# Edge tiles of 127 edges in place of 128 in a graph layer with gathered node rows

## The edit

A tile holds 127 edges. 206250 edges then fill 1625 tiles in place of 1612; the program works in quads, of which there are 407 in place of 403, so it issues 1628 gathers in place of 1612, each of 127 rows, and the loop has 102 turns with the last in place of 101. The added turn is a loop of one turn behind the blocks of four on ScalarE, VectorE and TensorE; GpSimd's and SyncE's loops run once more. The edge features of eight tiles are 128 x 1016 elements in place of 128 x 1024, and a quad is 508 edges. Instructions on a tile's partitions cover 127 of them; the one-hot matrix is still made on 128.

```diff
-TE = 128
+TE = 127
 TPG = 8
 QUAD = 4 * TE
...
-    NBLK = IT // 4
+    NBLK = (IT - 1) // 4
     PER = 2 * P
     EARLY = NBLK - 2
     assert GE == TPG * TE and D == 2 * P and NT == 2 * NPAIR + 1 and NQ == 13
-    assert IT == 4 * NBLK + 1 and KQ == 4 * (IT - 1) + 3 and G == 2 * IT and NTILE == 16 * IT
+    assert IT == 4 * NBLK + 2 and KQ == 4 * (IT - 1) + 3 and G == 2 * IT and NTILE == 16 * IT
...
                 act.dma_start(rows_of(out, 2 * b - 4, 2), out_sb[:]).then_inc(out_stored, 16)
+            seeds(4 * NBLK, IT - 1)
             act.wait_ge(flag_ready, 1)
...
             with dve.Fori(3, NBLK) as b:
                 block_of_iterations(b)
+            edge_iterations(4 * NBLK, IT - 1)
             dve.wait_ge(flag_ready, 1)
...
                 edge_iterations(b * 4 + 2, b * 4 + 4)
+            edge_iterations(4 * NBLK, IT - 1)
             flag = pe.value_load(far_flag[0:1, 0:1], min_val=0, max_val=N)
```

## The program it belongs to

```python
# x [6250, 256], src and dst [206250] (dst sorted), edge_attr_128 [206250, 128], all fp32 or int32
h = jnp.maximum(_layernorm(x, axis=-1), 0.0)
node_t = h @ W_node + b_node                   # [6250, 256]
edge_t = edge_attr_128 @ W_edge + b_edge       # [206250, 256]
messages = node_t[src] * edge_t
aggregated = jax.ops.segment_sum(messages, dst, num_segments=6250)
x = x + (aggregated @ W_out + b_out)
```

## Baseline

| what | before |
| --- | --- |
| median of 3 runs | 2132.93 us (2132.65 to 2133.44) |
| the profiled execution's own time | 2136.74 us |
| its span | 2134.9 us |
| GpSimd busy | 1549.1 us (73%), 1625 instructions, 1612 of them gathers |
| TensorE busy | 1711.7 us (80%) |
| VectorE busy | 910.7 us (43%) |
| ScalarE busy | 530.5 us (25%) |
| mean granted TensorE clock | 0.940 |
| the chain that ended last, by engine | POOL 43%, issue 27%, DMA 18%, DVE 5% |

### Profiler output for the unedited kernel

The page is one execution under the profiler, slowest core; times in us unless marked ns, Lnnn a source line. Parts: engine busy times, 40 slices in busy tenths (PEclk is TensorE's granted clock), DMA queues, the critical chain, the costliest instruction groups (busy, mean ns, idle before and its releaser), DMA issues.

```text
span 2134.9 us, 36423 instructions
## 1 busy us (share of the span) xinstructions
PE 1711.7 (80%) x10171; PEld 1493.3 (70%) x10171; DVE 910.7 (43%) x2030; ACT 530.5 (25%) x920; POOL 1549.1 (73%) x1625
## 2 busy tenths in 40 slices
PE   5788788788788788788778887887887888877887
PEld 4677677677677677677667776776776777766776
DVE  3543444444434434444444444444444444444443
ACT  4422222222222222222222222222222222222221
POOL 3177777777777777777777777777777777777775
PEclk9999999999999999999999999999999999999998
DMA  7255455555555555545555555555555555545453
GB/s 247 93 161 157 154 163 159 159 162 161 159 160 162 157 160 162 159 154 168 158 154 168 157 155 169 157 156 168 157 157 166 157 158 158 168 154 163 159 160 116
DMA packets 123610, 340.05 MB, mean 159 GB/s; under 512 B 30196, under 2 KB 44360, under 8 KB 123592
## 3 DMA queue, kind: packets, MB, share of 16 engines
q0 software_dynamic: 77376, 211.39, 34.7%
q1 hardware_dynamic: 39960, 122.42, 15.8%
q10 hardware_dynamic: 6256, 6.03, 0.8%
HBM read 326.92 MB, written 12.80 MB: 159 GB/s over the span
## 4 chain that ended last, share of the span: by engine, by line
POOL 43%; issue 27%; DMA 18%; DVE 5%; DVEq 3%; PE 2%; SPq 1%; POOLq 1%; ACT 0%; ACTq 0%
POOL gathered L278 43%; DMA gathered<-node_table,src_stage 17%; DVE msg L474 3%; DVEq L479 1%; PE ps_E L622 1%; DMA node_table<-msg 1%; PE ps_A L662 0%; DVE stat L387 0%; POOLq L283 0%; SPq L191 0%; DVE src_stage L486 0%; PE ps_E L648 0%; DVEq L473 0%; DVE aggT L482 0%; SPq L208 0%
## 5 line engine op out<-in xcount | busy, mean ns | idle before, releaser
L278 POOL DMA_INDIRECT gathered<-node_table,src_stage x1612 | 1531.2, 950 | 566.3 <-issue 441.4
L662 PEld LDWEIGHTS ps_A<-sel,msg 128*128 128x128 f32 x6448 | 882.5, 203 | 535.8 <-issue 443.4
L662 PE MATMUL ps_A<-sel,msg 128*128 128x80 f32 x6448 | 899.5, 286 | 385.5 <-DVE msg L474 384.6
L474 DVE TENSOR_TENSOR msg<-ps_E,gathered 128x512 f32<-128x512 f32 x806 | 554.1, 688 | 981.1 <-DMA gathered<-node_table,src_stage 949.2
L648 PE MATMUL ps_E<-we_sb,e_sb 128*128 128x256 f32 x3224 | 918.2, 410 | 0.0
L344 ACT COPY ps_E<-bias 128x512 f32<-128x512 f32 x802 | 472.9, 590 | 1532.7 <-DVE msg L474 1532.7
L648 PEld LDWEIGHTS ps_E<-we_sb,e_sb 128*128 128x128 f32 x3224 | 587.7, 202 | 51.5 <-issue 0.5
L461 DVE TENSOR_TENSOR sel<-ps_I,rel 128x320 f32<-128x320 f32 x403 | 194.3, 482 | 34.3 <-ACT aT_sb L358 33.5
L482 DVE TENSOR_TENSOR aggT<-aggT,ps_A 128x160 f32 x403 | 129.7, 322 | 149.6 <-issue 105.6
L622 PE MATMUL ps_E<-wn_sb,hT_sb 128*128 128x256 f32 x196 | 49.8, 400 | 16.3 <-DVE msg L410 9.7
L622 PEld LDWEIGHTS ps_E<-wn_sb,hT_sb 128*128 128x128 f32 x196 | 37.2, 200 | 22.9 <-issue 9.9
(11 more groups left out here) (50 smaller groups left out, 71.1 us busy)
## 6 DMA issues: line engine op xcount, KB each, us to landing
e_sb<-in_edge SPq DMA_DIRECT2D x202, 512.0 KB
gathered<-node_table,src_stage POOLq DMA_INDIRECT x1612
x_sb<-in_x SPq DMA_DIRECT2D x12, 512.0 KB, 10.7
node_table<-msg SPq DMA_DIRECT2D x24, 256.0 KB, 2.1
out<-out_sb ACTq DMA_DIRECT2D x23, 256.0 KB, 2.8
dst_i<-in_dst SPq DMA_DIRECT2D x1, 808.0 KB, 10.3
src_all<-in_src SPq DMA_DIRECT2D x1, 808.0 KB, 13.2
wn_sb<-in_w_node SPq DMA_DIRECT2D x1, 256.0 KB, 4.2
```

Source lines behind the costliest of these rows:

```text
L278: pool.indirect_dma_start(out=gathered[0:TE, s, j, :], out_offset=None, in_=node_table, in_offset=bass.IndirectOffsetOnAxis(ap=src_stage[0 ...
L474: nc.vector.tensor_tensor(msg[0:TE, q, :, :], ps_E[q][0:TE], gathered[0:TE, s, 2 * q:2 * q + 2, :], ALU.mult).then_inc(msg_ready, 1)
L662: last = nc.tensor.matmul(ps_A[u % 2][:, h, 0:WIN], msg[0:TE, j % 4, t, h * P:(h + 1) * P], sel[0:TE, u % 2, 2 * r + t, :], start=(r == 0 ...
```

## On the chip

The edit cost 132.6% of the run time.

The changed kernel takes 4960.07 us (4957.74 to 4963.27, 4 runs) against 2132.79 us (2132.46 to 2133.44, 4 runs): 2.3256 times the time before, 95% interval 2.3216 to 2.3297. Its profiled execution has a span of 4955.9 us, 2821.0 us more.

A forecast was written before the change was run, and what follows sets the result against it. The prediction took GpSimd's back-to-back gathers to bound the kernel: 2132.9 us plus 16 added gathers at 1.253 us (20.0 us), with nothing back from the missing row, gives 2153 us, range 2140 to 2200.

The forecast's parts named there:

- The bottleneck: In the loop GpSimd issues gathers back to back, 1.253 us each; other engines have slack, so their number sets the end.
- the price of one gather: GpSimd's instruction for each gather, taken as fixed at 0.95 us; if wholly proportional to rows, 7.4 ns less.
- The rival: Gathers' landing: 127 rows through one DMA engine, 22.1 us a turn in place of 20.05, about 2360 us; chance 0.15.
- the ring of eight gathers: In the loop, eight gathers, landing, multiplication and staging of the next indices: 22.1 us a turn in place of 20.05.
- the rival's own sum: Per loop turn: 10.0 + 3.2 - 0.46 + 7.35 + 2.0 = 22.1 us, some 210 us in all; chance 0.15.
- The rest of the sum: In the loop, 16 added gathers cost 20.0 us; the added turn's other work, smaller edge loads and products have slack.

## Review

### Why the prediction was wrong

**The bottleneck was named rightly.** It was said that GpSimd's row of gathers sets the end, at one gather per 1.253 us. After the change it still does: 4148.9 us of its 4955.9 us are gathers, with gaps of 0.30 us between most of them.

**The step that failed is the price of one gather.** The prediction took the 0.95 us that GpSimd spends on one gather as fixed, with at most 7.4 ns to be won from the missing row. Measured, a gather of 127 rows keeps GpSimd busy for 2.548 us, 1.60 us more, which is 2603 us over 1628 gathers. This is the main cause. With 128 rows fetched again and all else of the change kept, the kernel took 2156.12 us; with 127 rows fetched in the kernel before, and nothing else changed but that the places are set to zero once, it took 4919.28 us.

**Why one row fewer costs more.** 128 rows are shared by 16 DMA engines, eight each; 127 has no divisor up to 16 but 1, so one engine carries all. All 16 engines get as many descriptors as that one: the gather queue has 528 packets a gather in place of 48, 480 of them of 12 or 16 bytes. GpSimd's time goes by this length: 947 ns with eight rows on the busiest engine (128 rows), 1669 ns with 61 (122 rows), 2548 ns with 127, some 13.4 ns a row. The sharing is inferred from the packets, whose counts the rule gives exactly at 128, 127, 122 and 120 rows, and whose times fit: the first gather's data packets run one behind the other with 127 rows, and all 32 start within 0.61 us with 128. It isn't that GpSimd waits for the slower transfer: the first data packet starts 0.73 us behind the end of the first gather's instruction, and in the loop the instruction stays at 2544 to 2553 ns while the landing varies by 2.6 us. The Trainium skill (DMA: Bandwidth & Descriptors, the section on why a DMA increments its semaphore by 16 and not by 1) has the engine count as the largest number up to 16 that divides the slowest dimension of both sides of the copy, 1 for 127 partitions; the packets of these gathers agree for the gathered side (with the table's 6250 rows as the other, 128 rows would go over 2 engines, and the packets show 16).

**The rival was named, at 0.15, and priced on the wrong term.** It had 127 rows go through one engine, and counted only the longer landing, round the ring of eight gathers: about 2360 us. That landing grows was right: VectorE's multiplication starts 8.8 us (median) behind the end of the last gather that it needs, in place of 2.0 us, so 6.8 us more, where the rival had 7.35 - 0.46 = 6.9. But the landing hardly bounds the kernel. GpSimd's own time for each gather does, and that price was left at 0.95 us in the rival too.

Two smaller points. The rival started from 3.2 us between instruction and multiplication, which is a misreading: it was taken from the gather of 1203.03 us, but the multiplication of 1207.21 us needs four gathers, of which this is the last:

```profile
1204.28 0.95 POOL L278 DMA_INDIRECT gathered<-node_table,src_stage  x1 [0.30 <-issue]
```

It ends at 1205.23 us, so the way is 2.0 us, and with that the rival's own sum gives about 2240 us. Then, against the rule on engines the prediction held an exception: the Trainium skill (DMA: Bandwidth & Descriptors, the same section) has some direct software copies go over 16 engines whatever their rows. A gather is an indirect DMA, and the packets show no such sharing at 127 or 122 rows. The kernel before could not settle it, since 128 rows go over 16 engines either way.

**The rest of the sum held.** The 16 added gathers were put at 20.0 us, the only cost that the prediction counted. With 128 rows fetched in the changed kernel, where they are all that is left, the kernel was 22.4 us slower (1.0107 times, 1.009 to 1.0124). The added turn's code, the edge loads of 4064 bytes a partition and the matmuls on 127 rows or columns cost nothing that shows.

**A smaller term that nobody forecast: 195 us of idle time before gathers.** It is about 1 us about once in eight gathers, and the kernel with 128 rows has none of it. With the edge loads cut to an eighth of their bytes it is gone and the time falls to 4766.16 us. With 127 rows a gather doesn't start until the one four before it has landed: each of the 219 late ones starts 0.56 us behind that landing. The edge loads delay the landing, from 7.7 to 8.6 us (medians) behind the end of the instruction, and that is enough to be late; presumably they share the one engine that carries the gather, which no record names. About 5 of the 195 us are the ordinary gaps of the 16 added gathers.

The account by spans: 2603 us by the longer instruction, 15 us by the busy time of 16 more gathers, 195 us by idle time before gathers, together 2813 of 2821 us; 8 us are not assigned.

**What didn't matter.** TensorE's granted clock fell from 0.94 to 0.68, as its busy share went from 80% to 52%, and a matmul of the sums took 393 ns in place of 286. It waits for the rows all the same: nothing of the 2821 us needs it. The 128-row run has its clock back at 0.94 with no edit on TensorE.

### What to carry to other kernels

Choose the rows of an indirect DMA by their divisors up to 16, not by their count: 128 rows took 947 ns of GpSimd, 120 rows 986, 122 rows 1669, 127 rows 2548 (rows of 1 KB; no other counts were run). Where the data end at an awkward number, fetch padded rows up to the next good one; here one padded row a gather brings back 2804 us. When a change touches the shape of an instruction on the engine that sets the end, price the instruction anew with that shape: when the engine count of a transfer is in doubt, ask what it does to the issuing engine as well as to the landing.

### What was not expected of the hardware

- Engines without rows aren't left out: 15 x 127 fillers of 4 bytes, 7.6 KB, ride along with each gather of 127 rows.
- 120 rows, with eight on each of 15 engines, cost 986 ns where 128 cost 947, at the same 48 packets. Two of the packets are of 16 bytes, the share of the one idle engine. The cause of the 39 ns wasn't looked for.
- With 127 rows GpSimd holds a gather back until the one four before it has landed, and then starts it 0.56 us later. With 122 rows the limit isn't seen.
- VectorE's copy of eight index columns took 187 ns before, 702 ns in the changed kernel, 461 ns with 122 rows and 1599 ns with small edge loads. It is held up until a gather's instruction is over, but only from some point in it on: in the changed kernel all 196 copies that began at least 0.56 us into a gather, with over 0.18 us of it left, ended within 0.02 us of its end, and so did all 24 such copies in the kernel before; of the 96 there that began sooner into a gather, 90 did not. It was off the path here, and the cause wasn't isolated.
